# Grouping the PV evacuation by four tiles, and the FFN bias as an add on VectorE

**Profile.** One profiled execution on the slowest core, in us unless ns is written; L12 is line 12 of the kernel. 1 busy time (PEld: TensorE's weight loads), 2 busy tenths in 40 slices (PEclk: granted clock), 3 DMA queues, 4 the chain that ended last, 5 costly groups with the idle time before them and its releaser, 6 DMA issues.

```text
span 799.2 us, 9011 instructions; the slowest of 8 cores (790.0 to 799.2 us)
## 1 busy us (share of the span) xinstructions
PE 478.2 (60%) x3207; PEld 243.8 (31%) x3240; DVE 387.2 (48%) x839; ACT 189.5 (24%) x169; POOL 22.9 (3%) x26
## 2 busy tenths in 40 slices
PE   0000079990483773854945837739549349959997
PEld 0000023330161351442622613514326214423332
DVE  0599885657045244154252452451532627875222
ACT  0000000000172262451641722625516400000000
POOL 4000001000000000000000000000000000000000
PEclk9999999995595785875966957958759659988999
DMA  9700086406504021040040040380000047009523
GB/s 237 229 10 0 0 164 87 41 0 118 93 3 38 0 22 19 1 41 1 1 41 1 9 33 0 30 116 2 1 1 1 1 84 127 1 18 177 200 114 123
DMA packets 98957, 43.63 MB, mean 55 GB/s; under 512 B 93441, under 2 KB 93569, under 8 KB 98914
## 3 DMA queue, kind: packets, MB, share of 16 engines
q1 hardware_dynamic: 72002, 33.57, 17.5%
q0 software_dynamic: 26912, 9.49, 11.9%
HBM read 26.78 MB, written 8.39 MB: 44 GB/s over the span
## 4 chain that ended last, share of the span: by engine, by line
PE 55%; DVE 17%; issue 10%; ACT 9%; DMA 4%; SPq 2%; DVEq 1%; POOL 0%; ACTq 0%; POOLq 0%
PE PW L319 11%; PE PW L320 11%; PE PSQ L402 9%; PE PB L445 7%; PE PW L402 7%; DVE att_tmp L654 4%; DVE ln_tm L660 4%; ACT L560 3%; ACT ptm L560 3%; DMA ln_tm<-g2i 3%; SPq L269 2%; PE PB L638 2%; PE PW L633 2%; DVE rc L651 2%; DVE bnst L182 2%
## 5 line engine op out<-in xcount | busy, mean ns | idle before, releaser
L633 PE MATMUL PW<-vt,ptm 128*128 128x65 bf16 x128 | 28.6, 224 | 138.0 <-DVE ln_tm L660 120.1
L402 PE MATMUL PSQ<-ln_fm,wqkv_j 128*128 128x512 bf16 x249 | 71.5, 452 | 47.9 <-DMA ln_fm<-ln_tm 30.6
L319 PE MATMUL PW<-wffn,ln_fm 128*128 128x512 bf16 x250 | 97.2, 389 | 0.2
L320 PE MATMUL PW<-wffn,ln_fm 128*128 128x512 bf16 x250 | 96.8, 387 | 0.6 <-issue 0.5
L414 ACT ACT_TABLE_LOAD x32 | 41.1, 1283 | 180.9 <-PE PSQ L402 162.5
L311 PE MATMUL PW<-b,ones_s 1*128 1x512 bf16 x32 | 12.7, 396 | 115.0 <-DVE ln_tm L197 105.0
L331 DVE SCALAR_TENSOR_TENSOR x_tm<-PW,x_tm 128x1024 f32<-128x1024 f32 x32 | 39.2, 1225 | 73.6 <-PE PW L320 69.0
L423 DVE TENSOR_REDUCE chk<-kf 128x32 f32<-128x2048 bf16 x8 | 18.3, 2286 | 107.6 <-ACT kf L414 107.6
L191 ACT ACT_TABLE_LOAD x3 | 3.8, 1283 | 257.0 <-DVE mv L185 158.4
L560 ACT ACT_TABLE_LOAD x32 | 41.1, 1283 | 86.4 <-PE PSQ L541 34.5
L633 PEld LDWEIGHTS PW<-vt,ptm 128*128 128x128 bf16 x128 | 13.3, 104 | 156.0 <-issue 148.8
(11 more groups left out here) (85 smaller groups left out, 678.6 us busy)
## 6 DMA issues: line engine op xcount, KB each, us to landing
x_tm<-x_in SPq DMA_DIRECT2D x4, 2048.0 KB, 37.6
y_out<-x_tm SPq DMA_DIRECT2D x16, 512.0 KB
wqkv_j<-w_qkv POOLq DMA_DIRECT2D x8, 768.0 KB, 12.1
wout_sb<-w_out POOLq DMA_DIRECT2D x1, 2048.0 KB, 17.9
ln_fm<-ln_tm SPq DMA_TRANSPOSE x64, 3.3
ln_tm<-g1r POOLq DMA_DIRECT2D x1, 256.0 KB, 9.5
ln_tm<-g1i POOLq DMA_DIRECT2D x1, 256.0 KB, 10.6
gm_s<-gm POOLq DMA_DIRECT2D x1, 256.0 KB, 16.9
```

Of the source, the lines that this page charges most:

```text
L319: te.matmul(ps[:, 0:512], lhsT, wmat[:, f, 0:512], start=first, stop=last)
L320: mm = te.matmul(ps[:, 512:1024], lhsT, wmat[:, f, 512:1024], start=first, stop=last)
L402: mm = te.matmul(ps[:, half * 512:half * 512 + 512], wqkv_j[:, slot, part, f, :], ln_fm[:, f * T + tq * 512: f * T + (tq + 1) * 512], star ...
L633: te.matmul(pv[:, 0:65], ptA, vt[:, p * 130:p * 130 + 65], start=True, stop=True)
```

**Old kernel.**

| what | value |
|---|---|
| median of 3 runs | 806.41 us (800.4 to 806.67) |
| the profiled execution's own time | 801.12 us |
| span of its slowest core | 799.2 us |
| TensorE matmul busy | 478.2 us, 60% |
| VectorE busy | 387.2 us, 48% |
| ScalarE busy | 189.5 us, 24% |
| chain that ended last | PE 55%, DVE 17%, issue 10%, ACT 9% |
| mean granted clock of TensorE | 0.825 (1 is 2.4 GHz) |

**Computes.**

```python
x = x + 0.5 * ffn(layernorm(x))
x = x + attn(layernorm(x), W_qkv, W_out)
x = x + 0.5 * ffn(layernorm(x))

# ffn: a 1024x1024 matrix built from small tensor-train factors, and a bias
out_real = x_real @ W_real.T - x_imag @ W_imag.T + bias_real
out_imag = x_real @ W_imag.T + x_imag @ W_real.T + bias_imag

# attn: 16 heads of 64, in chunks of 64 tokens, causal within a chunk
attn = softmax(where(mask, -65000, q @ k.T * SCALE))
out_local = attn @ v
cross = sigmoid(q . cum_k * SCALE)        # cum_k, cum_v: sums of the means
out = out_local + cross * cum_v * 0.5     # of all chunks before this one
return out @ W_out
```

**Modification.** Three parts. (1) PV works in groups of four tiles: all eight PV matmuls, then four cross-term matmuls; VectorE takes two reciprocals, two multiplies and two adds over two tiles each. The next group's PV matmuls wait for the multiplies only, its cross-term matmuls for the adds. (2) The next iteration's QK matmuls wait for the Exp that read their PSUM bank, no longer for the last evacuation. (3) The bias is multiplied out once before each FFN stage and copied to SBUF (in the space of `qf`); the four bias matmuls per tile go, and VectorE adds the bias in an operation of its own (into the space of `vt`) before the one that adds to `x_tm`. The two memsets of `vt` move behind FFN1.

```diff
+        bias_sb = qf[:, 0:2048].bitcast(F32)
+        ffn_tmp = vt[:, 0:2048].bitcast(F32)
...
+            te.wait_ge(s_dve.h, wffn_done)
+            te.wait_ge(s_w.h, g_loads_done)
+            for hw in range(2):
+                te.matmul(PW0[:, hw * 512:hw * 512 + 512], ones2_s[0:1, :],
+                          b16[:, hw * 512:hw * 512 + 512], start=True, stop=False)
+                mm = te.matmul(PW0[:, hw * 512:hw * 512 + 512], ones2_s[0:1, :],
+                               blo[:, hw * 512:hw * 512 + 512], start=False, stop=True)
...
+            v.wait_ge(s_pe.h, bias_pe)
+            s_dve.inc(v.tensor_copy(bias_sb[:], PW0[:]))
...
-                    if kind == "ffn":
-                        te.matmul(ps[:, 0:512], ones2_s[0:1, :], b16[:, 0:512], start=True, stop=False)
-                        te.matmul(ps[:, 512:1024], ones2_s[0:1, :], b16[:, 512:1024], start=True, stop=False)
-                        te.matmul(ps[:, 0:512], ones2_s[0:1, :], blo[:, 0:512], start=False, stop=False)
-                        te.matmul(ps[:, 512:1024], ones2_s[0:1, :], blo[:, 512:1024], start=False, stop=False)
...
+                        mt = s_dve.inc(v.tensor_tensor(
+                            ffn_tmp[:], ps[:], bias_sb[:], AluOpType.add))
+                        v.wait_ge(s_dve.h, mt)
                         m = s_dve.inc(v.scalar_tensor_tensor(
-                            x_tm[:, base:base + DM], ps[:], 0.5,
+                            x_tm[:, base:base + DM], ffn_tmp[:], 0.5,
                             x_tm[:, base:base + DM], AluOpType.mult, AluOpType.add))
...
-                            te.wait_ge(s_act.h, prev_j_exp2 if ii % 2 == 0 else prev_j_exp3)
-                            te.wait_ge(s_dve.h, prev_j_evac15)
+                            te.wait_ge(s_act.h, prev_j_exp2)
+                    if ii == 1 and j > 0:
+                        te.wait_ge(s_act.h, prev_j_exp3)
...
             def emit_pv_group(q, bdcv_at=0, j=j):
...
+                    else:
+                        te.wait_ge(s_dve.h, evac_mult[q - 1])
...
+                    slotbase = (0, 130, 512, 642)
+                    for pp in range(4):
+                        p = 4 * q + pp
+                        base = slotbase[pp]
...
+                        te.matmul(PW0[:, base:base + 65], ptA,
+                                  vt[:, p * 130:p * 130 + 65], start=True, stop=True)
+                        mmD = te.matmul(PW0[:, base + 65:base + 130], ptB,
+                                        vt[:, p * 130 + 65:p * 130 + 130],
                                         start=True, stop=True)
+                    s_pe.inc(mmD)
+
+                    if q >= 1:
+                        te.wait_ge(s_dve.h, evac_done[q - 1])
+                    for pp in range(4):
+                        p = 4 * q + pp
+                        cr = PB6 if pp < 2 else PB7
+                        mmC = te.matmul(cr[:, (pp % 2) * 128:(pp % 2) * 128 + 128],
+                                        msig[:, p * 128:(p + 1) * 128], bdcv[:],
                                         start=True, stop=True)
+                    s_pe.inc(mmC)
...
+                    for half in range(2):
+                        pvh = PW0[:, half * 512:half * 512 + 260].rearrange(
+                            "p (s c2) -> p s c2", c2=65)
+                        marks.append(s_dve.inc(v.reciprocal(
+                            rc2[:, half, :], pvh[:, :, 64:65].squeeze(2))))
+                    for half in range(2):
+                        v.wait_ge(s_dve.h, marks[half])
...
+                        marks.append(s_dve.inc(v.tensor_tensor(
+                            att2[:, half, :].rearrange("p (s d) -> p s d", d=64),
+                            pvh[:, :, 0:64],
+                            rc2[:, half, :].unsqueeze(2).broadcast_to((128, 4, 64)),
+                            AluOpType.mult)))
+                    evac_mult.append(s_dve.n)
+                    for half in range(2):
+                        v.wait_ge(s_dve.h, marks[2 + half])
...
+                        s_dve.inc(v.tensor_tensor(
+                            ln_tm[:].rearrange("p (t c) -> p t c", c=DM)[
+                                :, t0:t0 + 2, j * 128:j * 128 + 128],
+                            crb[:, 0:256].rearrange("p (s c) -> p s c", c=128),
+                            att2[:, half, :].rearrange("p (s d) -> p s d", d=128),
+                            AluOpType.add))
+                evac_done.append(s_dve.n)
```

More of the change, by code:

```diff
@@ L79, in build_program @@
         pte2 = ptm
-        att_tmp = sbt("att_tmp", [128, 2, 128], BF16)
-        rc = sbt("rc", [128, 2, 2], F32)
+        att2 = sbt("att2", [128, 2, 256], BF16)
+        rc2 = sbt("rc2", [128, 2, 4], F32)
         chv = sbt("chv", [64, 130], BF16)
@@ L248, in _ @@
             s_dve.inc(v.tensor_tensor(blo[:], bias_f, b16[:], AluOpType.subtract))
-            s_dve.inc(v.memset(vt[:].rearrange("p (blk c) -> p blk c", c=130)[:, :, 64:65], 1.0))
-            s_dve.inc(v.memset(vt[:].rearrange("p (blk c) -> p blk c", c=130)[:, :, 129:130], 1.0))
             s_dve.inc(v.memset(bdcv[:], 0.0))
@@ L253, in build_program, with _ @@
         wffn_done = s_dve.n
+        @block.tensor
+        def _(te):
+            te.wait_ge(s_dve.h, wffn_done)
[5 more added lines that the diff above has]
+                               blo[:, hw * 512:hw * 512 + 512], start=False, stop=True)
+            s_pe.inc(mm)
+        bias_pe = s_pe.n
+        @block.vector
+        def _(v):
+            v.wait_ge(s_pe.h, bias_pe)
+            s_dve.inc(v.tensor_copy(bias_sb[:], PW0[:]))
+        bias_evac = s_dve.n
         def emit_transposes(wait_dve_at, wait_w_at):
@@ L288, in emit_ln_tail, with emit_mlp @@
             return emit_transposes(norm_marks, wait_w_at)
-        def emit_mlp(kind, wait_dma_at, with_stats, extra_pe_wait=0, marks_out=None):
+        def emit_mlp(kind, wait_dma_at, with_stats, extra_pe_wait=0, marks_out=None,
+                     bias_at=0):
             dve_marks = []
@@ L303, in _ @@
                             te.wait_ge(s_dve.h, wffn_done)
-                        else:
-                            te.wait_ge(s_w.h, extra_pe_wait)
+                            te.wait_ge(s_dve.h, bias_evac)
+                    if tb == 0 and kind != "ffn":
+                        te.wait_ge(s_w.h, extra_pe_wait)
                     if tb >= 2:
@@ L309, in _ @@
                     wmat = wffn if kind == "ffn" else wout_sb
-                    if kind == "ffn":
-                        te.matmul(ps[:, 0:512], ones2_s[0:1, :], b16[:, 0:512], start=True, stop=False)
-                        te.matmul(ps[:, 512:1024], ones2_s[0:1, :], b16[:, 512:1024], start=True, stop=False)
-                        te.matmul(ps[:, 0:512], ones2_s[0:1, :], blo[:, 0:512], start=False, stop=False)
-                        te.matmul(ps[:, 512:1024], ones2_s[0:1, :], blo[:, 512:1024], start=False, stop=False)
                     for f in range(NF):
                         lhsT = ln_fm[:, f * T + tb * 128: f * T + tb * 128 + 128]
-                        first = (kind != "ffn") and f == 0
+                        first = f == 0
                         last = f == NF - 1
@@ L330, in _ @@
                     if kind == "ffn":
+                        if bias_at:
+                            v.wait_ge(s_dve.h, bias_at)
+                        if dve_marks:
+                            v.wait_ge(s_dve.h, dve_marks[-1])
+                        mt = s_dve.inc(v.tensor_tensor(
+                            ffn_tmp[:], ps[:], bias_sb[:], AluOpType.add))
+                        v.wait_ge(s_dve.h, mt)
                         m = s_dve.inc(v.scalar_tensor_tensor(
-                            x_tm[:, base:base + DM], ps[:], 0.5,
+                            x_tm[:, base:base + DM], ffn_tmp[:], 0.5,
                             x_tm[:, base:base + DM], AluOpType.mult, AluOpType.add))
@@ L347, in build_program, with _ @@
             return nc
-        ffn1_done = emit_mlp("ffn", ln1_T, with_stats=True)
+        ffn1_done = emit_mlp("ffn", ln1_T, with_stats=True, bias_at=bias_evac)
+        @block.vector
+        def _(v):
+            v.wait_ge(s_dve.h, ffn1_done)
+            s_dve.inc(v.memset(vt[:].rearrange("p (blk c) -> p blk c", c=130)[:, :, 64:65], 1.0))
+            s_dve.inc(v.memset(vt[:].rearrange("p (blk c) -> p blk c", c=130)[:, :, 129:130], 1.0))
         if stop == "ffn1":
@@ L525, in build_program @@
             pv_pe = []
-            evac_pair = []
+            evac_mult = []
+            evac_done = []
             tanh_marks = []
@@ L556, in _ @@
                     if q >= 2:
-                        sc.wait_ge(s_pe.h, pv_pe[4 * (q - 2) + 3])
+                        sc.wait_ge(s_pe.h, pv_pe[q - 2])
                         sc.wait_ge(s_dve.h, mask_marks[q - 2])
@@ L610, in emit_pv_group @@
             def emit_pv_group(q, bdcv_at=0, j=j):
[L611 to L626, removed]
```

(72 more changed lines are left out.)

**Effect.** New time over old: 0.8276, so faster.

The changed kernel takes 664.98 us (median of 10 runs) against 804.36 us before (10 runs): a ratio of 0.8276, 95% interval 0.8256 to 0.8296. The span of the profiled execution's slowest core fell from 799.2 to 662.7 us; the mean granted clock rose from 0.825 to 0.879. Some executions of a kernel run in a slower state, with the cores of one die at a lower granted clock (one of ten of the changed kernel, 711.34 us); the ratios and the times of the experiments leave them out.

A forecast was written before the change was run, and what follows sets the result against it. The prediction took attention to be bound by latency, a ping-pong between TensorE and VectorE. From 806 us it took off 107 for attention's tails, 16 for FFN2 and 2 for FFN1, giving 681 us, range 662 to 708.

The forecast's parts named there:

- The tail as the bound, and a chain of handovers: Attention: bound by a TensorE-VectorE ping-pong; the PV tail shrinks from 25.6 to about 12 us an iteration, 107 us in all.
- 1.9 us of matmuls: PV tail in attention: TensorE's matmul time for one group of four tiles, within a period of 3.2 us.
- VectorE at 2.0 us a group, 0.43 us for 256 columns: PV tail: VectorE's time for four tiles, with a multiply going from 0.29 us for 128 columns to about 0.43 for 256.
- QK no longer waits for the last evacuation: Attention, end of an iteration: the next QK starts without that wait, part of the tail's cut from 25.6 to about 12 us.
- FFN2 16 us shorter: FFN2: TensorE-bound at 79 us, it shrinks to about 58 us plus one more VectorE operation at the end.
- FFN1 2 us shorter, VectorE becoming its bound: FFN1: VectorE's 48 us busy of 75 become 67, about 70 with gaps; less the bias copy, 2 us are saved.
- The clock: Thinner gaps keep TensorE at its lower clock in FFN1 and all QK and V stretches: about 880 us; slower, chance 0.015.

**Why the prediction was right, and where its terms were off.**

The prediction was 681 us, range 662 to 708; the kernel took 664.98 us, 139 us less than before. The main cause of the outcome is that the PV tail of each of the eight attention iterations, a chain in which TensorE and VectorE wait for each other in turn, shrank from 25.4 to 9.55 us. With the FFN stages put back as they were, the kernel still took 677.8 us, so that this part carries 128 us and the bias part 12 to 13.

Taken apart on the chip, in us of the stretch from the V matmuls to the next QK matmuls (38.0 before, 22.3 after): doing four tiles per handover on TensorE, with VectorE's operations and all waits as before, took off 5.4. Part of that is the order of the matmuls: in the kernel before, that order alone took off 1.15. The rest is 10.2, of which VectorE's form (6 operations of up to 256 columns in place of 12 dependent ones of up to 128) is worth 5.25 by itself, the QK matmuls' freedom from the last evacuation 1.9, PV's start at the multiplies 1.4, and 1.7 appear only where these meet. Four fewer round trips, and half the VectorE time in each that is left, are the two large pieces.

- **The tail as the bound, and a chain of handovers.** Right. The prediction had the tail at 12 us and 107 us saved in all; the traces show 9.55 us and 125.5. Of the 18 us that the forecast was too careful here, it gave back about 6 by being too hopeful of the two FFN stages (below), and 1 us more went into the output projection's stretch. So the total was nearer than its largest term.
- **"1.9 us of matmuls" for a group of four.** This is the step that was mis-sized. It doubled the pair's 0.9 us. At the lower clock level a group measured 1.25 us from its first matmul to VectorE's first operation, with PV waiting for the adds put back; in the changed kernel itself it is 0.99 us in the first group, and 1.35 us in the last, whose cross-term matmuls also wait for the adds. The pair's time was not the matmuls' own: it alternated between PV matmuls (128 rows) and cross-term matmuls (64 rows), and at each change the next matmul started 0.17 to 0.22 us after the one before, where two of a kind start 0.03 to 0.1 us apart. The pair had three such changes, the group of four has one. With the order alone changed in the kernel before, the pair went from 1.03 to 0.80 us. That is in line with the Trainium skill, "TensorEngine Tiling (Array Packing)", section Key Properties, by which changing the tiling mode drains TensorE; the trace shows the delay, not the drain. Three groups an iteration stand on the chain (ahead of both late Exps and ahead of QK). At 0.55 to 0.9 us each, an estimate from these rows, they make 2.1 of the 2.4 us by which the tail was shorter than forecast.
- **VectorE at 2.0 us a group, 0.43 us for 256 columns.** Right to within 0.3 us: two multiplies took 0.76 us together and a group 1.7 us. With VectorE put back to tile-by-tile operations a group took 3.6 us and the kernel 711.1 us. The Trainium skill, "VectorE: DVE Perf Modes", section Rules for kernel authors, says to minimize the count of operations and not the semaphores. The trace agrees on the count. It does not on the semaphores: a dependent operation started 0.1 us after the end of the one before, an independent one 0.08 us before that end.
- **QK no longer waits for the last evacuation.** Right in kind; with that wait put back the kernel took 678.5 us, 13.5 more.
- **FFN2 16 us shorter.** Nearly right, 14.8 us in the traces; with only the attention part changed, LN3 and FFN2 took 83.9 us, as before.
- **FFN1 2 us shorter, VectorE becoming its bound.** The bound was right, the sign wrong. From LN1's table load on ScalarE to LN2's it took 84.7 us before as a median of the eight cores, 84.7 with only the attention part changed, and 87.7 on every core of the changed kernel: the bias part cost 3 us. The estimate took "about 70" us, from VectorE's busy time with a guess for gaps. A tile took 4.57 us of VectorE, 16 of them 73 us, and LN1's first normalization came 3.2 us after that table load where it had come 2.0 us after it, since VectorE copies the bias first. The gaps between dependent operations, already seen in the attention rows, should have been counted here too: four a tile, three of 0.1 us and one of 0.31 us ahead of the bias add.
- **The clock.** The way to a slower kernel, TensorE staying at its lower clock, did not come about. The granted clock was 0.97 in FFN1 with TensorE busy 51.9 of 73 us, and the stretch of the 64 QK matmuls took 16.4 us after 16.8. Where a tail's shape was changed in part, the same QK matmuls took up to 0.75 us longer an iteration. So PV waiting for the adds cost 16 us: 1.4 us an iteration in the chain, 11 in all, and the rest in the QK matmuls, for which the sum had no term.

**What to carry to other kernels.**

Where two engines wait for each other in turn, count the round trips and the dependent operations in each, and price the wait between two dependent operations (0.1 us here) beside the operations. Making the unit of a handover larger pays twice: fewer handovers, and fewer fixed costs inside. But adding an operation to the engine that is about to become the bound takes the gain back: taking the bias off TensorE saved 14.8 us where VectorE had room (FFN2) and lost 3 us where it had none (FFN1). And when two traces are compared to within half a microsecond, look at the counts first: a single missing record moved a start by 0.4 us here.

**What the runs showed of the hardware that was not expected.**

- Alternating matmuls of 128 and 64 rows took 0.17 to 0.22 us from start to start at each change at the lower clock level, against 0.03 to 0.1 us between two of a kind; a change at the higher level took 0.13 us (320.52 to 320.65 in the changed kernel). Pairs of 64-row matmuls of different kinds (cross term and the next scores) interleaved without such a delay.
- The stretch of the same 64 QK matmuls took 16.4 to 17.4 us, with nothing different in it but what came ahead. Shortening what lies ahead by 1.15 us an iteration through the order of matmuls alone raised that stretch by 0.6 us, and left 3 us of the kernel's time where 9 were on offer.
